# A two-stage state-space and gated-FFN kernel: first stage rebuilt in slots, PSUM split by use, half of the forward join on GpSimd

## The chip, the cores and the metric

One core of a Trainium2 chip. The metric is the device time of one launch in microseconds (us). The kernel before took 3194.62 us (median of three runs, 3192.87 to 3195.44). The engines are TensorE (PE in the profile; PEld are its weight loads), VectorE (DVE), ScalarE (ACT), GpSimd (POOL) and SyncE (SP), which here only issues transfers.

## What is computed

The input x is 16 sequences of 512 positions by 256 channels, fp32. Four residual blocks follow each other, each on a layer norm of x:

```python
x = x + attn_a(layernorm(x))   # projection to 3 x 256; two rounds: v = longconv(v, filter) * gate
x = x + ffn(layernorm(x))      # silu(x Wg) * (x Wu), then Wd; 256 -> 768 -> 256
x = x + attn_b(layernorm(x))   # input projection, 4-tap conv, step sizes, scan over 512 positions, 16 states
x = x + ffn(layernorm(x))      # the same weights again
```

The long convolution is `irfft(rfft(v, 1024) * rfft(filter, 1024))[:512]` along the positions, for each channel.

## The kernel before

After a set-up of some 50 us (weights turned, split into leading and remaining digits, filter spectra made) there are two stages with a copy of x in HBM, `x_mid`, between them. **Stage one** does the first two blocks for all 16 sequences, **stage two** the other two.

**Stage one.** A sequence (a batch in the code) passes through three parts.

- Front: load `x_in`; layer norm (`ln_moment`, GpSimd's `ln_scale`, `ln_apply`); turning by TensorE, `put_turned` on ScalarE for the leading digits and `split` on VectorE for the rest; projection in three passes of fp32r (line 435) and `put_proj`, which adds the bias (line 627).
- Convolution, twice: the positions are dealt into four residues, and each gets a small transform by matmul (`dft`, line 447). ScalarE copies two residues out of PSUM (`put_odd`, line 533), VectorE folds them with the other two (lines 112 to 116) and joins the sums into four quarters (`join`, line 121: an add, then a subtract, each 128 partitions by 1024). Four products with the filter spectra follow (line 642), then four combines of real and imaginary shares on GpSimd (line 569), the output fold (`part`, lines 650 to 655) and a second `join`; then the inverse matmuls (`idft`, line 455) and the gate (line 662).
- FFN: residual add on GpSimd (line 577), layer norm, turning, gate and up matmuls (line 471), `silu` on ScalarE (line 527), the product with up on VectorE (line 669), down (line 480) and the residual add (line 675), then the store to `x_mid`.

`stagger` writes the order by hand: one `step` holds the convolution of one sequence, the FFN of the one before and the front of the one after, and each engine has its pieces between each other in a fixed order. Even and odd sequences have one half of PSUM each (four banks, `ps[p]`), which convolution, FFN and front of that sequence share, so the banks of one part must be drained before the next part of the same sequence begins.

```python
def step(conv, done, ahead):          # VectorE, lines 688 to 714, cut
    spectrum(*conv, 0, done)          # fold, join, four products
...
    part(*conv, 0)                    # after GpSimd's combines
...
    gate(*conv, 0)
    spectrum(*conv, 1)
```

**Stage two** is a software pipeline of 32 units per sequence. In each unit VectorE scans two states for 128 inner channels (line 1388), fed by GpSimd's `drive` (line 1341) and ScalarE's `decay` (line 1210), and TensorE sums the states (line 887). All other work of four sequences at once is put at slots between the units, by the tables `PE_AT`, `ACT_AT`, `POOL_AT` and `DVE_AT`: a number from -32 to 95 per piece, whose place within the unit loop fixes each engine's program order. A piece runs when its engine reaches it and its semaphores allow. Three PSUM banks serve that work, dealt out by tables (`in_bank`, `out_bank`, `z_bank` and others), and the waits on TensorE name the last reader of each bank.

Of the kernel before, what the change touches and what calls it, by code (L numbers as in the profile page):

```python
# [22 lines left out]
P = 128  # L23
B, L, D = 16, 512, 256
TT = L // P
# [22 lines left out]
PE_AT = dict(turn0=-27, in_=(-26, -25, -25, -24, -23, -23, -23, -22), conv=(-21, -21, -18, -17), step=(-14, -11, -7, -2), b=-9,  # L48
             z=(11, 20, 27, 36), out=(38, 38, 39, 41), turn1=47, gate=(48, 50, 55, 55, 57, 57), up=(57, 59, 59, 61, 62, 62),
             down=(63, 63, 63, 65))  # L50
ACT_AT = dict(apply0=-26, turned0=-25, put_in=(-23, -22, -22, -22, -21, -21, -20, -20), put_conv=(-17, -17, -16, -14), silu=-12,
              pre=(-10, -7, -3, 2), b=-5, exp=(-9, -6, -2, 3), log=(-7, -4, -1, 4), copy=(9, 17, 25, 34), apply1=48, turned1=49,
              gate=(51, 53, 58, 58, 60, 60), silu_g=61, onep=(-9, -6, -2, 4))
# [26 lines left out]
def build(nc, a, out):  # L80

    ctx = ExitStack()
    with ctx:
# [246 lines left out]
        with work:  # L330
# [6 lines left out]

# [4 lines left out]

            quarters = sb("quarters", [P, RES, 2 * D], F32, work)

# [6 lines left out]
            ps_all = [work.enter_context(nc.psum_tensor(f"ps{p}", [P, 4, 512], F32)) for p in range(2)]  # L351
            ps = [[ps_all[p][:, n, :] for n in range(4)] for p in range(2)]

            def sems(name):
                return [sem(f"{name}{p}") for p in range(2)]

            x_loaded, x_stored = sems("x_loaded"), sems("x_mid_stored")
            ln_stats, ln_moments, ln_rstd = sems("ln_stats"), sems("ln_moments"), sems("ln_rstd")
            ln_normed, ln_turned, xt_high, xt_low = sems("ln_normed"), sems("ln_turned"), sems("xt_high"), sems("xt_low")
            proj_done, proj_put = sems("proj_done"), sems("proj_put")  # L360
            dft_done, odd_put, spec_folded, spec_joined, spec_mul, spec_summed, spec_ready = (sems("dft_done"), sems("odd_put"), sems("spec_folded"), sems("spec_joined"), sems("spec_mul"),
                                                                        sems("spec_summed"), sems("spec_ready"))
            out_folded, idft_done, gate_put, x1_ready = sems("out_folded"), sems("idft_done"), sems("gate_put"), sems("x1_ready")
            gu_done, silu_done, hid_ready = sems("gu_done"), sems("silu_done"), sems("hid_ready")
            down_done, x2_ready = sems("down_done"), sems("x2_ready")

            def later(i):

                return not isinstance(i, int) or i > 0

            def stagger(eng, front, step, ffn):

                front(0, 0)
                step((0, 0), None, (0, 1))
                with eng.Fori(0, PAIRS - 1) as i:
                    step((i, 1), (i, 0), (i + 1, 0))
                    step((i + 1, 0), (i, 1), (i + 1, 1))
                step((PAIRS - 1, 1), (PAIRS - 1, 0), None)
                ffn(PAIRS - 1, 1)
# [4 lines left out]

            block = work.enter_context(nc.Block())

            @block.sync
            def _(sp):
                def front(i, p):
                    if later(i):  # L390

                        sp.wait_ge(x1_ready[p], i * TT)

                    sp.dma_start(x_in[p][:], a["L0_attn_a_x"].rearrange("(i b) (q r) d -> b i q r d", b=2, r=RES)[p, i]).then_inc(x_loaded[p], 16)

                def ffn(i, p):
                    sp.wait_ge(x2_ready[p], i * TT + TT)
                    sp.dma_start(x_mid.rearrange("(i b) (q r) d -> b i q r d", b=2, r=RES)[p, i], x_res[p][:]).then_inc(x_stored[p], 16)

                def step(conv, done, ahead):  # L400
                    if ahead:
                        front(*ahead)
                    if done:
                        ffn(*done)

                stagger(sp, front, step, ffn)
                all_stored(sp)

            @block.tensor
            def _(pe):  # L410
                def turn(i, p, w):

                    if w == 0 and later(i):
                        pe.wait_ge(x2_ready[p], i * TT)
                    if w == 1:
                        pe.wait_ge(gate_put[p], i * 2 * TT + 2 * TT)
                    for k in range(KD):
                        for t in range(TT):
                            if k == 0:
                                pe.wait_ge(ln_normed[p], i * 2 * TT + w * TT + t + 1)  # L420
                            mm = nc.tensor.transpose(ps[p][TURNED + k][:, t * P:(t + 1) * P], x_norm[:, t, k * P:(k + 1) * P], ident[:])  # L421
                        mm.then_inc(ln_turned[p], 1)

                def project(i, p, js):
                    pe.wait_ge(xt_high[p], i * 2 * KD + KD)
                    for j in js:
                        t, half = j // 2, j % 2
                        if j >= 4:
                            pe.wait_ge(proj_put[p], i * 2 * TT + j - 3)
                        cols = slice(0, 512) if half == 0 else slice(512, E)  # L430
                        for x_part, w_part in PASSES:
                            if x_part == 1 and j == 0:
                                pe.wait_ge(xt_low[p], i * 2 * KD + KD)
                            for k in range(KD):
                                mm = nc.tensor.matmul(ps[p][j % 4][:, 0:cols.stop - cols.start], x_parts[x_part][:, k, t * P:(t + 1) * P],
                                                      wp_parts[w_part][:, k, cols], start=((x_part, w_part) == PASSES[0] and k == 0),
                                                      stop=((x_part, w_part) == PASSES[-1] and k == KD - 1))
                        mm.then_inc(proj_done[p], 1)

                def dft(i, p, s):  # L440
                    if s == 0:
                        pe.wait_ge(proj_put[p], i * 2 * TT + 2 * TT)
                    else:
                        pe.wait_ge(gate_put[p], i * 2 * TT + TT)
# [1054 lines left out]
```

## Time and profile before

| | |
|---|---|
| median of three runs | 3194.62 us (3192.87 to 3195.44) |
| the profiled execution | 3194.9 us, its span 3193.1 us |
| busy over the span | PE 86%, DVE 78%, POOL 58%, ACT 47% |
| stage one | 50 to 1127 us: PE 902.08 us busy, DVE 838.12, POOL 348.76, ACT 131.70 |
| largest lines of stage two | drive L1341 1224.1 us, scan L1388 1150.8 us (512 of them), decays L1210 662.2 us |

The profile is of one execution. A busy engine is one with an instruction in it; matmuls are pipelined, so their recorded durations overlap, and the distance from start to start tells the cost. The "releaser" of a wait is the instruction whose end let it go. Stage one repeats with a period of one sequence, and so does stage two, so that one period of each is enough to read.

### The profile page before, as it was taken

Reading aid. Unit: us, or ns where it says so; the run is one execution under the profiler, and the core shown is the slowest. Engines: PE = TensorE matmul, PEld = TensorE weight load, DVE = VectorE, ACT = ScalarE, POOL = GpSimd, SP = SyncE. Lnnn points to the kernel's source line nnn. Section 1 sums busy time; section 2 is a strip of 40 time slices with the busy share of each in tenths; the row PEclk is TensorE's granted clock in tenths of the full one; section 3 lists DMA queues with packets and bytes.
Section 4 is the critical chain, followed back from the end, with each engine's and each line's share of the span. In section 5 each row is a group of like instructions: output and inputs, shape, how many; then the busy total and the mean of one; then the engine's idle time right before and its main releaser. Section 6 shows DMA issues by size and latency. Waiting matters only on the chain. (4 is left out here: it accounts for less than half of the span.)

```text
span 3193.1 us, 38106 instructions
## 1 busy us (share of the span) xinstructions
PE 2756.6 (86%) x13124; PEld 2077.0 (65%) x13124; DVE 2497.3 (78%) x2874; ACT 1487.9 (47%) x2293; POOL 1844.0 (58%) x968
## 2 busy tenths in 40 slices
PE   3688888888888877799998899899899999989978
PEld 3577777667767635566766666666666667666666
DVE  4887887888788518987888978878878878878892
ACT  3011111111111136576676675775775776766752
POOL 0333233334333218777867777777777777777790
PEclk7799999999999888899999999999999999999999
DMA  3000000000000010110210210101101102101100
GB/s 118 7 14 20 20 13 13 20 20 13 13 20 13 7 65 28 60 54 21 74 54 21 74 54 21 73 37 38 60 18 71 54 20 74 54 20 67 54 14 14
DMA packets 58216, 120.04 MB, mean 38 GB/s; under 512 B 8001, under 2 KB 35650, under 8 KB 58050
## 3 DMA queue, kind: packets, MB, share of 16 engines
q1 hardware_dynamic: 54336, 117.88, 10.4%
q8 instruction: 91, 1.49, 0.2%
q10 hardware_dynamic: 3714, 0.05, 0.1%
q14 instruction: 75, 0.61, 0.1%
HBM read 100.62 MB, written 17.30 MB: 37 GB/s over the span
## 5 line engine op out<-in xcount | busy, mean ns | idle before, releaser
L1341 POOL TENSOR_TENSOR drive<-b_all,du 128x1024 f32<-128x1024 f32 x512 | 1224.1, 2407 | 341.6 <-DVE state L1388 338.1
L1388 DVE TENSOR_TENSOR_SCAN state<-pd,drive 128x1024 f32<-128x1024 f32 x512 | 1150.8, 2275 | 208.8 <-issue 137.0
L1210 ACT ACTIVATE pd<-delta,a_neg 128x511 f32<-128x511 f32 x1024 | 662.2, 682 | 255.3 <-DVE state L1388 254.2
L887 PE MATMUL py<-ident,state 128*128 128x128 f32 x4096 | 528.5, 279 | 106.9 <-DVE state L1388 101.0
L887 PEld LDWEIGHTS py<-ident,state 128*128 128x128 f32 x4096 | 472.5, 144 | 218.8 <-DVE state L1388 130.0
L569 POOL TENSOR_TENSOR prod<-prod 128x512 f32<-128x512 f32 x128 | 256.2, 2031 | 440.9 <-DVE prod L642 440.9
L1049 PE MATMUL pm<-xh,w_dt 128*128 128x512 f32 x512 | 241.1, 616 | 36.5 <-ACT xh L1243 36.5
L1019 PE MATMUL pm<-m_hidden,tap_diag 128*128 128x512 f32 x512 | 227.8, 592 | 0.8 <-ACT xh L1238 0.8
L527 ACT ACTIVATE gated<-ps 128x512 f32<-128x512 f32 x96 | 57.5, 599 | 319.7 <-PE ps L471 273.3
L533 ACT COPY quarters<-ps 128x512 f32<-128x512 f32 x64 | 37.5, 586 | 347.7 <-PE ps L447 347.7
L1162 PE MATMUL pm<-wd,m_hidden 128*128 128x256 f32 x768 | 175.1, 385 | 26.1 <-DVE x_back L1436 25.0
L1049 PEld LDWEIGHTS pm<-xh,w_dt 128*128 128x128 f32 x512 | 98.1, 197 | 145.5 <-issue 143.1
L642 DVE TENSOR_TENSOR prod<-quarters,spec 128x1024 f32<-128x1024 f32 x128 | 184.3, 1500 | 0.0
L1162 PEld LDWEIGHTS pm<-wd,m_hidden 128*128 128x128 f32 x768 | 145.6, 193 | 48.8 <-DVE x_back L1436 28.1
L480 PE MATMUL ps<-wd,hidden 128*128 128x256 f32 x768 | 168.5, 379 | 0.8 <-DVE hidden L669 0.8
L455 PE MATMUL ps<-quarters,dft_inv 128*128 128x256 f32 x512 | 122.7, 395 | 47.2 <-DVE quarters L121 47.2
L1019 PEld LDWEIGHTS pm<-m_hidden,tap_diag 128*128 128x128 f32 x512 | 93.3, 189 | 102.2 <-issue 100.4
L480 PEld LDWEIGHTS ps<-wd,hidden 128*128 128x128 f32 x768 | 145.8, 190 | 21.0 <-DVE hidden L669 1.2
L520 ACT CAST x_t_hi<-ps 128x512 fp32r<-128x512 f32 x64 | 35.4, 588 | 262.0 <-PE ps L421 261.9
L121 DVE TENSOR_TENSOR quarters<-fold 128x1024 f32<-128x1024 f32 x128 | 150.9, 1220 | 1.7
L1413 DVE SCALAR_TENSOR_TENSOR onep<-onep,expo 128x512 f32<-128x512 f32 x64 | 113.4, 1772 | 43.2 <-ACT onep L1263 43.2
L455 PEld LDWEIGHTS ps<-quarters,dft_inv 128*128 128x128 f32 x512 | 98.5, 197 | 67.4 <-DVE quarters L121 54.3
(168 smaller groups left out, 4905.1 us busy)
## 6 DMA issues: line engine op xcount, KB each, us to landing
b_all<-b_mid SPq DMA_DIRECT2D x128, 512.0 KB, 6.2
x_in<-in_L_attn_a_x SPq DMA_DIRECT2D x16, 512.0 KB, 3.3
x_mid<-x_res SPq DMA_DIRECT2D x16, 512.0 KB, 2.6
x_front<-x_mid SPq DMA_DIRECT2D x16, 512.0 KB, 3.9
x_back<-x_mid SPq DMA_DIRECT2D x16, 512.0 KB, 4.8
out_x<-x_back SPq DMA_DIRECT2D x16, 512.0 KB, 2.9
filt<-in_L_attn_a_filter_time SPq DMA_DIRECT2D x1, 1024.0 KB, 12.5
w_in<-in_L_attn_b_W_in SPq DMA_DIRECT2D x1, 1024.0 KB, 14.2
```

The lines of the kernel that those rows point to most:

```text
L121: nc.vector.tensor_tensor(quarters[:, 2 * h:2 * h + 2, :], sums[:, 0], sums[:, 1], op).then_inc(done, 1)
L455: mm = nc.tensor.matmul(ps[p][r][:, :D], dft_inv[:, r, cs, :], quarters[:, r, cs * D:(cs + 1) * D], start=(cs == 0), stop=(cs == 1))
L480: mm = nc.tensor.matmul(ps[p][t][:, :D], hidden[:, m, t * P:(t + 1) * P], wd[:, m, :], start=(m == 0), stop=(m == KH - 1))
L569: nc.gpsimd.tensor_tensor(at[:, :, 0:D], at[:, :, 0:D], at[:, :, D:], op).then_inc(spec_summed[p], 1)
L642: nc.vector.tensor_tensor(prod[:, r, 2 * h:2 * h + 2], quarters[:, 2 * h:2 * h + 2], spec[:, s, 2 * h:2 * h + 2, r * D:r * D + 2 * D], ALU ...
L887: mm = nc.tensor.matmul(ps_y[:, t * P:(t + 1) * P], state[u % STATES][:, j, t * P:(t + 1) * P], ident[:], start=(g == 0 and j == 0 and t = ...
L1019: mm = nc.tensor.matmul(ps[conv_bank[k]][:], tap_diag[:, k, j, :], xh_pad[:, k, j:j + L], start=(j == 0), stop=(j == TAPS - 1))
L1049: mm = nc.tensor.matmul(ps[step_bank[m]][:], w_dt[:, k, m * P:(m + 1) * P], xh[p][:, k, :], start=(k == 0), stop=(k == KI - 1))
L1162: mm = nc.tensor.matmul(ps[down_bank[t]][:, :D], hidden[:, m, t * P:(t + 1) * P], wd[:, m, :], start=(m == 0), stop=(m == KH - 1))
L1210: e = nc.scalar.activation(decay[u % 2][:, j, 1:], delta[:, k, 1:], ACT.Exp, scale=a_neg[:, k, n:n + 1])
L1341: nc.gpsimd.tensor_tensor(drive[u % DRIVES][:], b_all[:, g * GN:(g + 1) * GN, :], du[:, k, :].unsqueeze(1).to_broadcast([P, GN, L]), ALU.m ...
L1388: nc.vector.tensor_tensor_scan(state[u % STATES][:].rearrange("p g n -> p (g n)"), decay[u % 2][:].rearrange("p g n -> p (g n)"), drive[u ...
```

## The change

**Stage one** gets the scheme of stage two. There are 48 slots per sequence, four sequences are live, and tables (`PE1_AT` and so on) give each piece a slot; slot 52, say, lies 52 slots after the start of the sequence's own sweep, thus at place 4 of the next sweep. Sorted, TensorE's order in one sweep is: FFN turning; gates and ups; first inverse transform; front turning; second forward transform; projection tile 0; down 0; tiles 1 and 2; down 1; tiles 3 to 5; second inverse transform; next forward transform.

PSUM is split by use: four banks `ps_c` for the convolution, four `ps_f` for front and FFN. Pairs of 256-wide pieces (gates, down tiles, the last projection columns) share a bank and are read by one instruction of 512. The layer norm is applied by ScalarE (`scale` and `bias`), for which VectorE makes a small `shift`. The second half of the forward join moves to GpSimd (`halve`); the inverse join writes into unused columns of `prod`. The amount of matmul work is the same.

**Stage two**: slots move by one to three places, and some banks change, with the waits that belong to them.

```diff
+SLOTS = 48
+SP1_AT = dict(load=-13, store=84)
+PE1_AT = dict(turn0=-27, proj=(-22, -18, -18, -15, -12, -10), dft0=(-3, -3, -3, -1), idft0=(19, 20), dft1=(23, 23, 23, 25),
+              idft1=(40, 42), turn1=49, gate=(52, 56, 56, 58, 59, 66), up=(53, 54, 60, 62, 65, 66), down=(77, 81))
+ACT1_AT = dict(apply0=-32, turned0=-27, odd=(-3, 23), apply1=50, turned1=52, silu=(53, 55, 56, 59, 61, 63))
+POOL1_AT = dict(scale0=-28, combine=(7, 36), residual=(39, 39, 42, 47), scale1=53, halve=(6, 28))
+DVE1_AT = dict(moment=(-36, 47), shift=(-31, 50), split=(-22, 54), proj=(-18, -14, -13, -5, -4, -1), fold=(5, 27), spec0=(6, 10),
+               spec1=(29, 32), out=(16, 38), gate0=(23, 25), gate1=(46, 47), hidden=(57, 58, 61, 62, 67, 68), residual4=(83, 96))
...
+            turn_bank = ((2, 3), (0, 1))
+            proj_bank = (0, 2, 3, 1, 2, 3)
+            gate_bank = (2, 1, 2, 3, 0, 0)
+            up_bank = (3, 0, 1, 2, 3, 1)
+            down_bank = (1, 0)
+            dft_bank = ((0, 1, 2, 3), (2, 3, 0, 1))
+            idft_bank = ((0, 1), (2, 3))
...
+                def halve(b, s):
+                    n = b * ORDER + s
+                    pool.wait_ge(spec_folded, n * 5 + 5)
+                    if not (at(b, 0) and s == 0):
+                        pool.wait_ge(spec_mul, n * 4)
+                    nc.gpsimd.tensor_tensor(quarters_in[:, 2:4, :], fold[:, 0], fold[:, 1], ALU.subtract).then_inc(spec_halved, 1)
...
+                def spectrum(b, s, h):
+                    n = b * ORDER + s
+                    if h == 0:
+                        dve.wait_ge(spec_folded, n * 5 + 5)
...
+                        nc.vector.tensor_tensor(quarters_in[:, 0:2, :], fold[:, 0], fold[:, 1], ALU.add).then_inc(spec_joined, 1)
...
+                    if h == 0:
+                        dve.wait_ge(spec_joined, n + 1)
+                    else:
+                        dve.wait_ge(spec_halved, n + 1)
+                    for r in range(2):
+                        nc.vector.tensor_tensor(prod[:, r, 2 * h:2 * h + 2], quarters_in[:, 2 * h:2 * h + 2],
+                                                spec[:, s, 2 * h:2 * h + 2, r * D:r * D + 2 * D], ALU.mult).then_inc(spec_mul, 1)
...
+                def gate_x(b, p, s, q):
+                    dve.wait_ge(idft_done, b * 4 + s * 2 + q + 1)
...
+                    nc.vector.tensor_tensor(proj[p][:, 2 * q:2 * q + 2, 0:D], ps_c[idft_bank[s][q]][:].rearrange("p (t n) -> p t n", t=2),
+                                            proj[p][:, 2 * q:2 * q + 2, (s + 1) * D:(s + 2) * D], ALU.mult).then_inc(gate_put, 1)
```

ScalarE's normalisation, and in stage two the slots and banks (of the tables, the entries that move):

```diff
+                    for t in range(TT):
+                        nc.scalar.activation(x_norm[:, t, :], x[:, t, :], ACT.Identity, scale=moments[p][:, w, t, 2:3],
+                                             bias=shift[p][:, w, t, :]).then_inc(ln_normed[w], 1)
...
-             z=(11, 20, 27, 36), out=(38, 38, 39, 41), turn1=47, gate=(48, 50, 55, 55, 57, 57), up=(57, 59, 59, 61, 62, 62),
-             down=(63, 63, 63, 65))
+             z=(10, 20, 27, 36), out=(38, 38, 38, 41), turn1=47, gate=(48, 50, 55, 55, 56, 56), up=(57, 59, 59, 61, 62, 62),
+             down=(63, 63, 63, 67))
...
-POOL_AT = dict(scale0=-28, fix=(-5, -2, 0, 6), du=(-1, 0, 6, 11), scale1=45, gate_y=(18, 28, 34, 40))
+POOL_AT = dict(scale0=-29, fix=(-5, -3, 0, 7), du=(-2, -2, 9, 14), scale1=47, gate_y=(21, 28, 32, 40))
...
-DVE_AT = dict(moment0=-32, shift0=-28, pads=-28, delta=(-6, -3, 1, 7), skip=(12, 23, 30, 38), residual=(39, 39, 41, 42), moment1=43,
-              shift1=45, hidden=(61, 61, 62, 62, 63, 63), residual4=(66, 68, 68, 68), lost=(-9, -6, -2, 3), split=(-26, 49))
+DVE_AT = dict(moment0=-32, shift0=-30, pads=-25, delta=(-6, -3, 1, 10), skip=(11, 21, 30, 38), residual=(39, 40, 41, 43), moment1=44,
+              shift1=45, hidden=(61, 61, 62, 62, 63, 63), residual4=(66, 68, 69, 69), lost=(-9, -6, -2, 3), split=(-26, 49))
...
-            out_bank = (1, 2, 1, 2)
-            in_bank = (0, 2, 0, 1, 0, 1, 2, 0)
+            out_bank = (1, 2, 0, 2)
+            in_bank = (1, 2, 0, 1, 0, 1, 2, 1)
...
-            z_bank = (1, 2, 1, 1)
+            z_bank = (0, 2, 1, 1)
```

## Rows read from the trace of the kernel before

**Rows 1.** Busy time by stretch: length, then PE, PEld, DVE, ACT, POOL (instructions), clock.

```profile
447.37:511.60 64.23, 56.03 (x249) 45.76 (x249) 52.05 (x93) 8.18 (x14) 21.92 (x14) 0.95 0.04 16
2066.00:2188.87 122.87, 112.48 (x570) 81.42 (x569) 101.70 (x86) 83.22 (x127) 93.42 (x47) 1.00 0.14 48
```

**Rows 2.** Line 577, the residual add of stage one: ns min/median/max, first and last start.

```profile
L577 POOL TENSOR_TENSOR x_res<-x_in,proj x64: 722/730/745, 125.0 to 1086.0; 128x256 f32<-128x256 f32 x64
```

**Rows 3.** Timeline of TensorE in stage one: start, us, line, operation, tiles [idle before].

```profile
454.30 1.64 PE L421 MATMUL ps<-ident,x_norm 128*128 128x128 f32 x8
...
462.14 0.62 PE L471 MATMUL ps<-x_t_hi,wu_hi 128*128 128x512 f32 x2
...
463.50 0.62 PE L471 MATMUL ps<-x_t_hi,wg_hi 128*128 128x512 f32 x2
...
481.11 3.61 PE L447 MATMUL ps<-proj,dft_fwd 128*128 128x256 f32 x16
484.56 10.52 PE L480 MATMUL ps<-wd,hidden 128*128 128x256 f32 x48
497.77 1.97 PE L421 MATMUL ps<-ident,x_norm 128*128 128x128 f32 x8 [2.68 <-DVE x_res L675]
500.41 1.22 PE L435 MATMUL ps<-wp_hi,x_t_hi 128*128 128x512 f32 x2 [0.68 <-ACT x_t_hi L520]
...
504.42 0.65 PE L435 MATMUL ps<-wp_hi,x_t_hi 128*128 128x512 f32 x2
...
506.53 3.62 PE L455 MATMUL ps<-quarters,dft_inv 128*128 128x256 f32 x16
509.80 0.81 PE L435 MATMUL ps<-wp_hi,x_t_hi 128*128 128x512 f32 x2
```

**Rows 4.** Busy time by stretch, as in rows 1, behind two pauses of TensorE.

```profile
497.37:499.37 2.00, 1.60 (x8) 1.57 (x8) 0.34 (x2) 0.45 (x1) 1.37 (x2) 0.56 0.33 133
2119.00:2125.00 6.00, 3.94 (x17) 2.41 (x16) 3.48 (x2) 5.95 (x6) 6.00 (x3) 1.00 0.00 0
```

**Rows 5.** Timeline of VectorE in stage one, as in rows 3.

```profile
450.45 1.40 DVE L605 BATCH_NORM_STATS2 stats<-x_res 128x6 f32<-128x256 f32 x4
...
453.74 1.38 DVE L613 TENSOR_SCALAR x_norm<-x_res,moments 128x256 f32<-128x256 f32 x4 [1.14 <-POOL moments L107]
...
484.76 0.69 DVE L112 TENSOR_TENSOR fold<-ps,quarters 128x512 f32<-128x512 f32 x1 [2.76 <-PE ps L447]
...
487.35 2.36 DVE L121 TENSOR_TENSOR quarters<-fold 128x1024 f32<-128x1024 f32 x2
489.62 6.76 DVE L642 TENSOR_TENSOR prod<-quarters,spec 128x1024 f32<-128x1024 f32 x4
...
501.00 1.22 DVE L650 TENSOR_TENSOR fold<-prod 128x1024 f32<-128x1024 f32 x1
...
503.52 2.36 DVE L121 TENSOR_TENSOR quarters<-fold 128x1024 f32<-128x1024 f32 x2
```

**Rows 6.** GpSimd: two lines of all the run, and the timeline at a convolution.

```profile
L1341 POOL TENSOR_TENSOR drive<-b_all,du x512: 2336/2367/2825, 1193.0 to 3113.3; 128x1024 f32<-128x1024 f32 x171
...
L569 POOL TENSOR_TENSOR prod<-prod x128: 1259/2177/4483, 81.3 to 1073.8; 128x512 f32<-128x512 f32 x128
...
490.92 7.81 POOL L569 TENSOR_TENSOR prod<-prod 128x512 f32<-128x512 f32 x4 [17.84 <-DVE prod L642]
```

**Rows 7.** Groups of ScalarE's instructions in stage two: busy us, mean ns, idle before.

```profile
L1223 ACT ACTIVATE m_norm<-x_back,m_shift,m_moments 128x256 f32<-128x256 f32 x4 | 2.1, 588 | 0.0
```

**Rows 8.** Timelines of TensorE and VectorE in one sample of stage two.

```profile
2074.32 1.99 PE L1081 MATMUL pm<-w_out,z_silu 128*128 128x256 f32 x8
...
2089.66 0.42 DVE L1427 TENSOR_TENSOR x_back<-pm,x_back 128x256 f32<-128x256 f32 x1 [4.35 <-PE pm L1083]
...
2123.09 3.67 PE L1049 MATMUL pm<-xh,w_dt 128*128 128x512 f32 x8 [2.06 <-ACT xh L1243]
...
2182.05 2.86 PE L1162 MATMUL pm<-wd,m_hidden 128*128 128x256 f32 x12 [1.71 <-DVE x_back L1436]
```

More of the change, by code:

```diff
@@ L360, in build @@
[L360 to L379, printed above, removed]
+            shift = two("shift", [P, 2, TT, 1])
@@ L388, in _, with part @@
             def _(sp):
[L389 to L406, printed above, removed]
+                src = a["L0_attn_a_x"].rearrange("b (q r) d -> b q r d", r=RES)
+                dst = x_mid.rearrange("b (q r) d -> b q r d", r=RES)
+                def part(b, p, half, s):
+                    if s == SP1_AT["load"]:
+                        if not at(b, 0) and not at(b, 1):
+                            sp.wait_ge(x1_ready, (b - 1) * TT)
+                        sp.dma_start(x_in[p][:], src[b]).then_inc(x_loaded[p], 16)
+                    if s == SP1_AT["store"]:
+                        sp.wait_ge(x2_ready, b * 2 + 2)
+                        sp.dma_start(dst[b], x_res[p][:]).then_inc(x_stored[p], 16)
+                pipeline(sp, part)
                 all_stored(sp)
@@ L512, in _, with part @@
-                stagger(pe, front, step, ffn)
+                    mm.then_inc(down_done, 1)
+                def part(b, p, half, s):
+                    for q in range(2):
+                        if s == PE1_AT["down"][q]:
+                            down(b, q)
+                    if s == PE1_AT["turn1"]:
+                        turn(b, 1)
+                    for m in range(KH):
+                        if s == PE1_AT["gate"][m]:
+                            gate(b, m)
+                        if s == PE1_AT["up"][m]:
+                            up(b, m)
+                    for o in range(ORDER):
+                        for n in range(RES):
+                            if s == PE1_AT["dft%d" % o][n]:
+                                dft(b, p, o, n)
+                        for q in range(2):
+                            if s == PE1_AT["idft%d" % o][q]:
+                                idft(b, o, q)
+                    if s == PE1_AT["turn0"]:
+                        turn(b, 0)
+                    for j in range(6):
+                        if s == PE1_AT["proj"][j]:
+                            project(b, j)
@@ L553, in _ @@
                 nc.scalar.preload_act_table_set("silu_and_others")
-                stagger(act, front, step, ffn)
+                pipeline(act, part)
                 all_stored(act)
@@ new lines, in part @@
+                def part(b, p, half, s):
+                    for o in range(ORDER):
+                        if s == POOL1_AT["halve"][o]:
+                            halve(b, o)
+                        if s == POOL1_AT["combine"][o]:
+                            combine(b, o)
+                    for t in range(TT):
+                        if s == POOL1_AT["residual"][t]:
+                            residual(b, p, half, t)
+                    if s == POOL1_AT["scale1"]:
+                        ln_scale(b, p, 1)
+                    if s == POOL1_AT["scale0"]:
+                        ln_scale(b, p, 0)
```

651 lines of the change are left out of this document (396 added, 255 removed).

## The prediction

> **What bounds the kernel now.** The busy time by stretch comes first, to see which engine is full [rows 1]. In one batch of stage one (64.23 us) TensorE is busy for 56.03, VectorE for 52.05, GpSimd for 21.92, ScalarE for 8.18. So two engines are nearly full and neither is entirely. In one sample of stage two (122.87 us) TensorE has 112.48, VectorE 101.70. The row of the residual add gives the pace of stage one [rows 2]: from 125.0 to 1086.0 lie 15 batches, 64.07 us each.
>
> Next comes TensorE's order in time, to price its work by start-to-start spacings, since recorded durations overlap [rows 3]. One time tile of the projection: 504.42 to 506.53, 2.11 us; four make 8.44. A forward transform 481.11 to 484.56, 3.45, twice 6.90. An inverse one 506.53 to 509.80, 3.27, twice 6.54. One gate or up tile: 462.14 to 463.50 is 1.36, twelve make 16.3. Down 10.52, two rounds of transposes at 1.64 make 3.3. Sum: 52.0 us per batch, and the change alters none of it. The other 12 us of the period are pauses and slow matmuls. The largest pause is 2.68 us, for VectorE's FFN residual add [rows 3]; behind it the granted clock is at 0.56 of full [rows 4], the lower level, 1.2 GHz, coming in, and the same six pieces of the projection take 500.41 to 504.42, 4.01 us in place of 2.11.
>
> Last, VectorE and GpSimd around the convolution [rows 5, 6], for the latency of its chain: fold, join, four products, GpSimd's four combines, partial output, second join, inverse transform, gate. VectorE does all that in program order with FFN and projection work in fixed places between. That fixed order, in one PSUM half per batch, makes the pauses. Stage one is set by waits between two nearly full engines, not by one engine.
>
> **The change, part by part.**
>
> *VectorE's load.* Removed: the second half of the forward join, one 128x1024 add, 1.18 (a pair is 2.36 in one row, 2.27 by starts), twice a batch, 2.3; the normalisations, two times 1.37, 2.7 [rows 5]. Pairing the gates, FFN residuals and last projection columns into 512-wide instructions saves about 0.1 a pair; two small shifts cost 0.4. VectorE goes from 52 to 47 us. ScalarE gets eight normalisations of 0.588 [rows 7], 4.7 us, on an engine busy for 8.18 of 64: hidden, except in one place below. GpSimd gets two halves of 128x1024; the nearest row is the drive product of that size, 2.37 [rows 6]: 21.9 becomes 26.6. The DMAs stay one load and one store per batch; the store now stands behind the next load in SyncE's queue, and the load waits only for residual adds that are a whole batch old.
>
> *The lock between VectorE and GpSimd.* A combine is 1.26 alone, but the median is 2.18 and the longest 4.48 [rows 6]; the four products are 6.76 with GpSimd at work, where the same size is 1.18 each in the join [rows 5]. From the join's start (487.35) to the end of the last combine (490.92 plus 7.81) is 11.4, about what the parts add to: 2.3 + 4.7 + 5.0. The two engines take turns, they don't overlap. So I add the parts: one join half 1.14, the moved half 2.37, products 4.6, combines 5.0: 13.1 us from the end of the fold to the last combine, against 11.4 now. The move frees VectorE and makes the chain longer. If they ran side by side, GpSimd alone would set the end, 2.4 + 5.0 = 7.4.
> The Trainium skill says this too (SBUF — State Buffer, "Who interferes with whom"): a VectorE instruction with two SBUF inputs and a GpSimd instruction that reads SBUF exclude each other for their whole length. By that rule, which the stretched combines bear out, the chain is 13.1; without it the period below would be 0.4 us shorter, 6 us in the whole run.
>
> *TensorE's pauses in the new order*, sorted from the slot tables; each step is priced from rows 3, 5, 6 and 7.
> (a) Behind the second inverse transform TensorE has only the next batch's forward transform (3.45), then the FFN's transposes (1.64), then the gates. The gates need: gate product 0.7 (512 wide, as the first fold step), two residual adds 1.5 [rows 2], last statistics and merge 1.15 (450.45 to the scale before 453.74), GpSimd's scale with its hand-off 1.14 (VectorE does two queued instructions of 0.6 in it), shift 0.2, four normalisations on ScalarE 2.05 (0.7 more than on VectorE), the second transposes 0.95, the copy 0.68 (the wait in the row at 500.41). Sum 8.4, less 5.1 of TensorE's work: pause 3.3.
> (b) Before the second inverse transform TensorE has the projection 8.44 and down 10.52, 18.96. The chain: fold 2.59, 13.1, partial output 2.52, first join half 1.18: 19.4. Pause 0.4.
> (c) Before the first inverse transform stand the gates, 8.4 + 16.3 = 24.7 after the start of (a). The chain: the fold ends near 7.3 (queued behind the shift), plus 13.1, 20.4; but VectorE's output step is queued behind the fourth hidden product, which needs the ninth gate or up tile, 8.4 + 9 x 1.36 + 0.7 = 21.3; plus 3.7 is 25.0. Pause 0.3.
> (d) The last transform waits for a gate, 0.7; the next batch's transposes (1.64) stand there: nothing.
> Pauses 4.0. Draining and refilling around them is about 1.5: now the busy time is 56.03 for 52.0 of work, of which some 2.5 is the slow clock behind the 2.68 pause (1.9 on the six pieces, the rest around them). Period 52.0 + 4.0 + 1.5 = **57.5 us**. Bounds: 54 (the pause of (a) and most refills gone), 64 (every gain eaten).
>
> Over 15 periods: 15 x (64.07 - 57.5) = 98.5 us. The first batch and the last FFN run almost alone before and after: the longer ScalarE step and chain cost some 4, the shorter work on VectorE returns about as much: 0, bounds -8 to +8.
>
> *Stage two* is the same work in slightly moved slots and banks. A down tile goes two slots later, where TensorE now pauses 1.71 for a residual add; the last output residual goes one later, where VectorE pauses 4.35 [rows 8]. Most that could come back: 1.71 plus one scan of 2.2 (1150.8 us over 512 scans), near 4 us a batch, 62 us. But these pauses lie where the other engine is full, and the pause of 2.06 for ScalarE stays. On the other side, a third output tile now stands in the slot of the first two, ahead of that slot's successors; a tile is 2.0 [rows 8], and if the scans come that much later in each batch it costs 32 us. I take a gain of 0.5 a batch, 8 us, nearest to none because the amount of work is unchanged.
>
> Sum against the profiled execution, 3194.9 (span 3193.1): 3194.9 - 98.5 - 8 = 3088.4, say 3088. The median of the runs, 3194.62, is the same for this purpose.
>
> **The rivals.**
> 1. *The clock falls at pause (a).* For it: the 2.68 pause brought the lower level [rows 3, 4], and (a) is 3.3 us of waiting with thin transposes in the middle. Against: a pause of 2.06 in stage two [rows 8] stands in a stretch at clock 1.00 [rows 4], and (a) falls into pieces under 2 us. Price: the same 2.5 of matmul time, on the path through the gates. Period 60.0: 15 x 4.07 = 61, so 3194.9 - 61 - 8 = 3126.
> 2. *Slower: the clock stays low through the FFN.* Place: gate and up tiles, now 1.36 each, become 2.6 (the factor 4.01 to 2.11). All twelve slow add 14.7, period 72.2; 15 x 8.1 = 122 more, less 8: 3309. It decides from the sixth slow tile on, since 6 x 1.23 is over the 6.6 us gained. Against it: today full speed is back at 504.42, under 7 us after the pause [rows 3].
> 3. *Stage two gains all its pauses*: 62 in place of 8, 3034.
> 4. *Stage two loses 2.0 a batch* to the third tile in one slot: 3088 + 8 + 32 = 3128.
> 5. *No change: VectorE's fixed order again makes every step of the chain wait for one filler.* Ten steps at 0.6 is 6 us, period 63.5: 3194.9 - 8.5 = 3186 or a little more.
>
> **How the numbers follow.** Forecast 0.45; rivals 0.27, 0.07, 0.10, 0.06, 0.05. The range takes in rivals 1, 3 (nearly) and 4 and a period of 55 to 62: 3035 to 3165. Rival 2, rival 5 and the outer ends are left out. Faster by over 0.2% (6.4 us, about what a measurement of this kernel can tell from no change): the forecast, 1, 3, 4 and part of 5, 0.89. Within it 0.03. Slower 0.08.
>
> **What would show it.** Residual adds of stage one 57 to 58 us apart; stage two at 122 to 123 us a batch. TensorE's largest pause before the FFN's transposes and gates, for ScalarE's normalisation. The moved half between 2.4 and 4.5 us long, and 13 us from fold to last combine. If the gates take 1.36 a tile behind pause (a), rival 1 is out; if the largest pause stands before an inverse transform, my sum for the chain is too short. A period above 62, or a stage two that moves by more than 40 us, makes the prediction wrong.

## The result, and the profile after

The changed kernel takes 3080.01 us (median of four runs, 3078.23 to 3084.18), beside 3195.03 for the kernel before in the same comparison: ratio 0.9642, 95% interval 0.9625 to 0.9659. The span of the profiled execution went from 3193.1 to 3082.4 us, 110.7 less. Stage one, taken to the first load of stage two, ends 64.3 us earlier (1062.80 us for 1127.06), and the rest is 46.4 shorter.

The total lies 8 us from the predicted 3088, but that is luck: two misses cancel in it. Stage one gave 64 in place of 98.5, stage two 46 in place of 8.

First the residual add of stage one, as in [rows 2].

```profile
L749 POOL TENSOR_TENSOR x_res<-x_in,proj x64: 721/726/734, 128.2 to 1021.6; 128x256 f32<-128x256 f32 x64
```

From first to last are 15 periods of 59.56 us; before it was 64.07, predicted 57.5. (The row runs from the first add of the first sequence to the fourth add of the last. From first add to first add the periods are 59.36 and, before, 63.77: each figure read from this row is 0.2 to 0.3 too long, and the differences hardly change.) Then the busy time by stretch, one period of each stage, with the columns of [rows 1].

```profile
546.00:605.56 59.56, 55.26 (x249) 45.56 (x247) 49.51 (x76) 12.24 (x22) 24.97 (x16) 0.94 0.05 18
1741.14:1861.00 119.86, 112.88 (x570) 82.98 (x569) 99.08 (x86) 82.56 (x127) 94.91 (x47) 0.99 0.14 50
```

VectorE is at 49.5 in a period (predicted 47), GpSimd at 25.0 (26.6), and TensorE is still busy for 55.3, for 52.0 us of work: the clock is at 0.94 here. A sequence of stage two takes 119.9 us where it took 122.9.

The timeline of TensorE shows where the clock went, and the three pauses that the prediction priced.

```profile
543.53 3.62 PE L545 MATMUL pc<-proj,dft_fwd 128*128 128x256 f32 x16
549.21 0.33 PE L466 MATMUL pf<-ident,x_norm 128*128 128x128 f32 x1 [2.07 <-ACT x_norm L683]
...
550.69 0.77 PE L466 MATMUL pf<-ident,x_norm 128*128 128x128 f32 x5 [0.16 <-ACT x_norm L683]
552.18 1.22 PE L590 MATMUL pf<-x_t_hi,wg_hi 128*128 128x512 f32 x2 [0.72 <-ACT x_t_hi L689]
553.20 1.05 PE L590 MATMUL pf<-x_t_hi,wg_lo 128*128 128x512 f32 x2
554.05 1.05 PE L590 MATMUL pf<-x_t_lo,wg_hi 128*128 128x512 f32 x2
...
558.27 0.62 PE L613 MATMUL pf<-x_t_hi,wu_lo 128*128 128x512 f32 x2
558.73 0.62 PE L613 MATMUL pf<-x_t_lo,wu_hi 128*128 128x512 f32 x2
...
572.49 3.69 PE L564 MATMUL pc<-prod,dft_inv 128*128 128x256 f32 x16 [0.63 <-DVE prod L839]
...
599.87 3.69 PE L564 MATMUL pc<-prod,dft_inv 128*128 128x256 f32 x16 [0.39 <-DVE prod L839]
```

From the forward transform to the first gate are 8.65 us (552.18 less 543.53): pause (a), predicted as 8.4 for the same stretch. The pauses before the inverse transforms are 0.63 and 0.39, predicted 0.3 and 0.4. But a pair of gate matmuls now takes 0.85 from start to start (553.20 to 554.05), where it takes 0.46 from 558.27 on (to 558.73). The busy time by stretch, of 2 us each, puts the granted clock beside it.

```profile
550.00:552.00 2.00, 1.13 (x7) 0.67 (x6) 1.43 (x4) 1.58 (x4) 0.74 (x1) 0.84 0.88 274
552.00:554.00 2.00, 1.82 (x4) 1.49 (x5) 2.00 (x3) 0.12 (x1) 1.63 (x1) 0.50 0.30 121
...
558.00:560.00 2.00, 2.00 (x10) 1.65 (x9) 0.40 (x1) 0.00 (x0) 1.49 (x2) 0.95 0.00 0
```

The clock stands at 0.50, the lower level of 1.2 GHz, from 552 to 558: seven pairs start in 6.09 us (552.18 to 558.27) that at 0.455 each would take 3.2. This is the prediction's rival 1. Not every sequence has it so long: in the one whose first residual add is at 484.4 only three pairs are slow (493.82 to 496.54), and it lasts 58.4 us, where those with seven last 59.3 to 60.0.

The chain of the convolution, on VectorE and then on GpSimd:

```profile
582.92 0.42 DVE L124 TENSOR_TENSOR fold<-pc,quarters_in 128x256 f32<-128x256 f32 x1
583.37 1.22 DVE L813 TENSOR_TENSOR quarters_in<-fold 128x1024 f32<-128x1024 f32 x1
584.63 4.39 DVE L822 TENSOR_TENSOR prod<-quarters_in,spec 128x1024 f32<-128x1024 f32 x2
...
589.54 3.91 DVE L822 TENSOR_TENSOR prod<-quarters_in,spec 128x1024 f32<-128x1024 f32 x2
```

```profile
583.50 3.30 POOL L736 TENSOR_TENSOR quarters_in<-fold 128x1024 f32<-128x1024 f32 x1 [15.01 <-DVE fold L124]
587.97 7.87 POOL L743 TENSOR_TENSOR prod<-prod 128x512 f32<-128x512 f32 x4 [1.16 <-DVE prod L822]
```

From the end of the fold (583.34) to the end of the last combine (595.84) are 12.5 us, predicted 13.1. The moved half takes 3.30, with VectorE's half and the first product standing beside it.

### The profile page after: what moved, and what is told of

Read it like the earlier page. It is cut to its first block and busy times, and to the rows that moved or that the text cites. A ratio compares the mean times of both kernels' runs of the same rounds, so it can differ in the third digit from the quotient of the medians.

```text
span 3082.4 us, 38599 instructions
## 1 busy us (share of the span) xinstructions
PE 2739.2 (89%) x13124; PEld 2084.5 (68%) x13124; DVE 2416.1 (78%) x2618; ACT 1545.3 (50%) x2421; POOL 1924.3 (62%) x1000
## 5 line engine op out<-in xcount | busy, mean ns | idle before, releaser
L736 POOL TENSOR_TENSOR quarters_in<-fold 128x1024 f32<-128x1024 f32 x32 | 92.0, 2876 | 307.8 <-DVE fold L124 307.8
L697 ACT COPY quarters_in<-pc 128x512 f32<-128x512 f32 x64 | 37.5, 586 | 422.2 <-PE pc L545 422.2
L822 DVE TENSOR_TENSOR prod<-quarters_in,spec 128x1024 f32<-128x1024 f32 x128 | 211.9, 1696 | 3.0
L703 ACT ACTIVATE gated<-pf 128x512 f32<-128x512 f32 x96 | 57.5, 599 | 232.4 <-PE pf L590 169.9
L633 PE MATMUL pf<-wd,hidden 128*128 128x256 f32 x768 | 170.7, 379 | 0.9 <-DVE hidden L855 0.9
L564 PE MATMUL pc<-prod,dft_inv 128*128 128x256 f32 x512 | 123.4, 396 | 43.4 <-DVE prod L839 43.4
L633 PEld LDWEIGHTS pf<-wd,hidden 128*128 128x128 f32 x768 | 145.6, 190 | 22.0 <-DVE hidden L855 1.3
L564 PEld LDWEIGHTS pc<-prod,dft_inv 128*128 128x128 f32 x512 | 98.4, 197 | 65.8 <-issue 52.7
L1267 PE MATMUL pm<-w_out,z_silu 128*128 128x256 f32 x512 | 124.6, 386 | 0.8 <-DVE xh L1608 0.8
L749 POOL TENSOR_TENSOR x_res<-x_in,proj 128x256 f32<-128x256 f32 x64 | 45.1, 726 | 117.0 <-DVE proj L849 117.0
```

The lines of the kernel that those rows point to most:

```text
L564: mm = nc.tensor.matmul(ps_c[idft_bank[s][q]][:, h * D:(h + 1) * D], dft_inv[:, r, cs, :], prod[:, cs, r, D:], start=(cs == 0), stop=(cs = ...
L633: mm = nc.tensor.matmul(ps_f[down_bank[q]][:, h * D:(h + 1) * D], hidden[:, m, t * P:(t + 1) * P], wd[:, m, :], start=(m == 0), stop=(m == ...
L822: nc.vector.tensor_tensor(prod[:, r, 2 * h:2 * h + 2], quarters_in[:, 2 * h:2 * h + 2], spec[:, s, 2 * h:2 * h + 2, r * D:r * D + 2 * D], ...
L1267: nc.tensor.matmul(ps[out_bank[t]][:, :D], z_silu[p][:, k, t * P:(t + 1) * P], w_out[:, k, :], start=(k == 0), stop=False)
```

## The experiments

Each ratio is against the kernel before on the same chip; the changed kernel has 0.9642. 0.001 is 3.2 us.

**Do the two parts add up?** e1 has the new stage one with the tables, banks and waits of the old stage two.

```diff
-PE_AT = dict(turn0=-27, in_=(-26, -25, -25, -24, -23, -23, -23, -22), conv=(-21, -21, -19, -17), step=(-14, -11, -7, -2), b=-9,
+PE_AT = dict(turn0=-27, in_=(-26, -25, -25, -24, -23, -23, -23, -22), conv=(-21, -21, -18, -17), step=(-14, -11, -7, -2), b=-9,
...
```

> The changed stage one with the slots and banks of stage two as before. Theory from the two profiles: stage one is worth 64 us, stage two 46, and they add up, so 3080 + 46 = 3126 us, with a sequence of stage two at 122.9 us again. Rival (stage two is faster because of what stage one leaves behind, for example the clock): 3080 to 3090.

Measured 3130.89 us, ratio 0.9797 (0.9781 to 0.9814), residual adds 59.53 apart, output stores of stage two 122.9 apart. So stage two is worth 0.0155, 49 us, against 46 in the profile, and no effect of one stage on the other shows beyond what the intervals leave open (some 5 us).

**Is it the clock?** e2 gives TensorE four matmuls, whose result is overwritten, in place of the largest pause.

```diff
+                def keep_busy(b):
...
+                    for n in range(FILL):
+                        nc.tensor.matmul(ps_f[gate_bank[0]][:, 0:2 * NBIN], dft_fwd[:, 0, 0, :], dft_fwd[:, 0, :, :], start=True, stop=True)
...
+                        keep_busy(b)
```

> Four matmuls of 128x256 whose result is overwritten by the first gate stand in TensorE's pause ahead of the FFN's transposes, 1.7 us of work in a pause of 2.07 us. Theory (the pause lets the granted clock fall, and the first six pairs of gate and up matmuls at 0.85 us in place of 0.46 cost 2.4 us on the path): clock at 1.00 there, period of stage one 59.3 to about 56.8, total 3080 - 15 x 2.5 = 3042 us. Rival (the slow pairs are hidden, the path goes through VectorE): clock up, period 59, total 3075 to 3085. Rival (the clock falls all the same): nothing changes, 3080 to 3085.

Measured 3064.0, ratio 0.9585 (0.9569 to 0.9601), 58.37 per sequence: 1.2 less, about half of the 2.5 expected. TensorE in two sequences that follow each other:

```profile
539.35 0.33 PE L467 MATMUL pf<-ident,x_norm 128*128 128x128 f32 x1 [0.34 <-ACT x_norm L693]
...
542.31 1.11 PE L591 MATMUL pf<-x_t_hi,wg_hi 128*128 128x512 f32 x2 [0.73 <-ACT x_t_hi L699]
543.22 1.05 PE L591 MATMUL pf<-x_t_hi,wg_lo 128*128 128x512 f32 x2
...
598.16 0.73 PE L467 MATMUL pf<-ident,x_norm 128*128 128x128 f32 x2 [0.51 <-ACT x_norm L693]
...
601.03 0.73 PE L591 MATMUL pf<-x_t_hi,wg_hi 128*128 128x512 f32 x2 [0.73 <-ACT x_t_hi L699]
601.60 0.63 PE L591 MATMUL pf<-x_t_hi,wg_lo 128*128 128x512 f32 x2
```

With the large pause down to 0.34 the first sequence still falls to slow gates, and the next, with about the same gaps, does not. So the long pause is not all of the cause. What is left between it and the gates are the thin transposes, with the short waits in and behind them. e5 therefore fills those as well, and has five matmuls in place of four in the large pause.

```diff
+                            if w == 1 and k == 0 and t < TT - 1:
+                                fill(1, 1)
...
+                    if w == 1:
+                        fill(3, 1)
...
+                    fill(FILL, 2)
```

> As the changed kernel, with the pause filled more densely: five matmuls of 128x256 ahead of the FFN's transposes, one of 128x128 behind each of the first three transposes and three behind the last. With four matmuls the clock stayed up in every second sequence only, and the period alternated between 57.2 us (clock up) and 58.8 (clock down). Theory (the low clock is what my sum of 57.5 us left out): clock up in every sequence, period 57.2, total 3080 - 15 x 2.3 = 3045 us. Rival (the alternation has another cause): period 58 and total about 3060 again.

Measured 3051.46, ratio 0.9556 (0.9543 to 0.9569). Residual adds, and the busy time of a stretch of some six periods:

```profile
L766 POOL TENSOR_TENSOR x_res<-x_in,proj x64: 720/726/732, 128.1 to 990.7; 128x256 f32<-128x256 f32 x64
```

```profile
253.00:613.00 360.00, 352.12 (x1689) 294.98 (x1687) 313.35 (x481) 76.99 (x138) 160.23 (x102) 1.00 0.05 18
```

57.51 us per sequence (57.29 from first add to first add), at clock 1.00 throughout this stretch. This is the predicted period, reached only where the clock stays up. The clock costs the change 2.05 a sequence; rival 1 had priced it at 2.5.

**What is the moved half worth?** e3 gives it back to VectorE, in the new slots.

```diff
-                        if s == POOL1_AT["halve"][o]:
-                            halve(b, o)
...
+                    if h == 0:
+                        nc.vector.tensor_tensor(quarters_in[:, 2:4, :], fold[:, 0], fold[:, 1], ALU.subtract).then_inc(spec_halved, 1)
```

> Both halves of the forward join on VectorE again, the rest as changed; the second half stands behind the first two products. Theory (the lock makes the moved half lengthen the chain from fold to last combine by 1.2 us, and VectorE has room): chain of the second convolution 13 to 12 us, TensorE's pause of 0.4 before the second inverse transform goes, period 59.3 to 58.9, total 3070 to 3082 us. Rival (VectorE's load sets the period, so the 2.3 us per batch come back): 3080 + 16 x 2.3 = 3117 us.

Measured 3064.9, ratio 0.959 (0.9574 to 0.9606), 58.37 per sequence: faster than with the move. Pause (b) is gone (line 564 starts at 587.21 without a wait), but the timeline of TensorE shows something else too.

```profile
541.30 1.22 PE L590 MATMUL pf<-x_t_hi,wg_hi 128*128 128x512 f32 x2 [0.73 <-ACT x_t_hi L689]
542.33 1.05 PE L590 MATMUL pf<-x_t_hi,wg_lo 128*128 128x512 f32 x2
543.18 1.05 PE L590 MATMUL pf<-x_t_lo,wg_hi 128*128 128x512 f32 x2
544.03 0.81 PE L613 MATMUL pf<-x_t_hi,wu_hi 128*128 128x512 f32 x2
544.68 0.63 PE L613 MATMUL pf<-x_t_hi,wu_lo 128*128 128x512 f32 x2
```

The slow stretch ends after three pairs and part of a fourth, not after seven; in the changed kernel a sequence with three slow pairs also takes 58.4. So e3 does not price the move. e6 does: e3's edit upon e5, where the clock is up in both.

> The densely filled pause and both halves of the forward join on VectorE; against the run with the filled pause alone it shows what the moved half does where the clock doesn't differ. Theory (lock; the chain is shorter by 1.2 us, of which TensorE's pause of 0.4 before the second inverse transform is on the path): period 0.4 to 0.8 us shorter, 56.6, total 3033 to 3040 us. Rival (VectorE's load): period 2.3 longer, about 3080. Rival (the gain of 15 us in the run without filling was only a shorter slow spell of the clock): no difference, 3045.

Measured 3048.27, ratio 0.9546 (0.9532 to 0.956), beside 0.9556 for e5; 57.52 per sequence beside 57.51. In this order the moved half neither gains nor costs anything that the intervals (some 6 us for the two together) would show. e3's gain per sequence was mostly the shorter slow stretch, so far as these runs tell. e6 and e5 both beat both kernels, and can't be told apart.

**What would the move alone have done to the kernel before?** e8 adds only that to it.

```diff
-                    join(quarters, fold, spec_joined[p])
+                    nc.vector.tensor_tensor(quarters[:, 0:2, :], fold[:, 0], fold[:, 1], ALU.add).then_inc(spec_joined[p], 1)
...
+                    nc.gpsimd.tensor_tensor(quarters[:, 2:4, :], fold[:, 0], fold[:, 1], ALU.subtract).then_inc(spec_halved[p], 1)
```

> The kernel before, and of the change only the second half of the forward join on GpSimd. Theory (lock): VectorE has 1.14 us less per convolution, the chain from fold to last combine becomes 1.2 longer, 12.6 us; period 64.1 within 0.7 either way, 3185 to 3206 us. Rival (VectorE's load sets the period): 64.1 - 2.3 = 61.8, total 3160 us.

Measured 3262.13, ratio 1.0206 (1.0192 to 1.022), 68.37 per sequence: 4.3 slower, which neither side expected. Timelines of VectorE and of GpSimd:

```profile
484.65 2.43 DVE L641 TENSOR_TENSOR quarters<-fold 128x1024 f32<-128x1024 f32 x1
```

```profile
483.62 2.37 POOL L567 TENSOR_TENSOR quarters<-fold 128x1024 f32<-128x1024 f32 x1 [3.96 <-DVE fold L116]
```

GpSimd's half runs until 485.99, and VectorE's half, 1.22 in the changed kernel (583.37), takes 2.43, as much as both halves before [rows 5, 2.36]. VectorE wins nothing, the hidden products behind come later, and TensorE waits 3.56 for them (1.23 in the kernel before, at 466.24); behind that wait its matmuls are slow, a second time in a sequence:

```profile
494.56 1.22 PE L472 MATMUL ps<-x_t_hi,wu_hi 128*128 128x512 f32 x2 [3.56 <-DVE hidden L675]
495.58 1.05 PE L472 MATMUL ps<-x_t_hi,wu_lo 128*128 128x512 f32 x2
```

The granted clock is 0.50 from 494 to 498. Over eight sequences TensorE's waits for VectorE's residual add, hidden product and second join grow from 43.0 to 59.6 us, 2.1 of the 4.3 a sequence; the rest is left to the second slow stretch.

**Is the normalisation on ScalarE the price of pause (a)?** e4 returns the FFN's four normalisations to VectorE; e7 does the same with the join half on VectorE and the pauses filled (four matmuls in the large one, where e6 has five).

```diff
-                    if s == ACT1_AT["apply1"]:
-                        ln_apply(b, x_res[p], p, 1)
...
+                        nc.vector.tensor_scalar(x_norm[:, t, :], x[:, t, :], moments[p][:, 1, t, 0:1], moments[p][:, 1, t, 2:3],
+                                                ALU.subtract, ALU.mult).then_inc(ln_normed[1], 1)
```

> The FFN's normalisation on VectorE again (four instructions of 0.33 us by starts, ScalarE's four are 0.5), without the small shift. Theory: TensorE's pause is some 0.5 us shorter and the transposes follow each other faster, so the gates start about 1.1 us earlier: period 58.2, total about 3063 us, and if the pause is then short enough for the clock to stay up, another 2.4 us per batch: 3027 us. Rival (the next fold, which now stands 1.4 us later on VectorE, is on the path): 3080 to 3100 us.

> In addition the FFN's normalisation on VectorE again. Theory: the stretch from the second inverse transform to the first gate is 1 us shorter, period 55.8, total 3025 us, the fastest so far. Rival (the fold behind it on VectorE is on the path now): 3040 to 3050.

e4: 3070.15, ratio 0.9607 (0.9591 to 0.9623), 58.85 per sequence, with some sequences at full clock behind the pause and some not, so inconclusive on the price. e7: 3050.21, ratio 0.9553 (0.954 to 0.9566), 57.84 per sequence, no better than e6. With the clock up, the place of the normalisation is worth nothing that these runs can tell; the expected 3025 was wrong.

**What in stage two gave 49 us?** Four runs undo one group of entries each in the changed kernel. Not undone by any of them are the banks, some other slots of TensorE and VectorE, and ScalarE's table (`ACT_AT`), of which fourteen entries move by one place as well, though the lines shown of the change leave them out.

```diff
-             down=(63, 63, 63, 67))
+             down=(63, 63, 63, 65))
```

> The change with one entry undone: the last down tile of stage two back from slot 67 to 65. The changed kernel takes 3080, a sequence of stage two 119.9 us in it and 122.9 in the kernel before. Theory 1 (TensorE's pause of 1.71 for the residual add in front of that tile [rows 8] was paid in full): the pause returns, 1.5 to 1.9 a sequence, 16 of them, 24 to 30 us: stage two 121.6 a sequence, 3107. Theory 2 (the gain is the output residual's): the pause returns, but takes the place of another in the same sequence; 119.9, 3080. Rival: the gain is spread over many entries, this one is worth 5 to 15 us: 3085 to 3095.

```diff
-DVE_AT = dict(moment0=-32, shift0=-30, pads=-25, delta=(-6, -3, 1, 10), skip=(11, 21, 30, 38), residual=(39, 40, 41, 43), moment1=44,
+DVE_AT = dict(moment0=-32, shift0=-30, pads=-25, delta=(-6, -3, 1, 10), skip=(11, 21, 30, 38), residual=(39, 39, 41, 42), moment1=43,
```

> The change with one row of VectorE's table undone in stage two: output residuals at 39, 39, 41, 42 in place of 39, 40, 41, 43, and the statistics behind them at 43 in place of 44. Theory 2 (VectorE's pauses of 1.86 and 4.35 for output tiles [rows 8] were the cost): they return, and a scan of 2.2 comes later by as much in each sequence: 16 times 2.2 is 35 us, stage two 122.1 a sequence, 3115. Theory 1 (the gain is the down tile's): VectorE's pauses return and cost nothing, as TensorE sets the end: 3080. Rival: spread, 3085 to 3095.

```diff
-             z=(10, 20, 27, 36), out=(38, 38, 38, 41), turn1=47, gate=(48, 50, 55, 55, 56, 56), up=(57, 59, 59, 61, 62, 62),
+             z=(10, 20, 27, 36), out=(38, 38, 39, 41), turn1=47, gate=(48, 50, 55, 55, 56, 56), up=(57, 59, 59, 61, 62, 62),
```

> The change with one entry undone: the third output tile of stage two back from slot 38 to 39, so that the scans' sums of one unit stand ahead of it again. Theory: the tile in the earlier slot is what the output residuals need; without it VectorE waits for the third tile, up to 2.0 a sequence, 32 us: 3112. My prediction's rival 4 said the opposite, that three tiles in one slot cost 2.0 a sequence: then this run is at 3048. Rival: the tile is 2 us early or late in a queue that has slack there: 3080 within 5.

```diff
-POOL_AT = dict(scale0=-29, fix=(-5, -3, 0, 7), du=(-2, -2, 9, 14), scale1=47, gate_y=(21, 28, 32, 40))
-DVE_AT = dict(moment0=-32, shift0=-30, pads=-25, delta=(-6, -3, 1, 10), skip=(11, 21, 30, 38), residual=(39, 40, 41, 43), moment1=44,
+POOL_AT = dict(scale0=-29, fix=(-5, -2, 0, 6), du=(-1, 0, 6, 11), scale1=47, gate_y=(18, 28, 34, 40))
+DVE_AT = dict(moment0=-32, shift0=-30, pads=-25, delta=(-6, -3, 1, 7), skip=(11, 21, 30, 38), residual=(39, 40, 41, 43), moment1=44,
```

> The change with the feeding of the scans undone: GpSimd's pieces of the step sizes and gates (fix, du, gate of the output) and VectorE's last delta at the slots of the kernel before. Theory: the gain of stage two lies at the residual adds and down tile alone; 3080 within 5. Rival: these pieces carry the rest of the 49 us; whatever the runs with the down tile, the residuals and the output tile leave over appears here, 10 to 30 us: 3090 to 3110, and VectorE's waits for GpSimd's drive grow in the trace.

| undone | us | ratio (interval) | against the change |
|---|---|---|---|
| e9, down tile | 3082.08 | 0.9639 (0.9623 to 0.9655) | none |
| e10, output residuals | 3102.62 | 0.9704 (0.9688 to 0.972) | +0.0062, 20 us |
| e11, output tile | 3081.56 | 0.9642 (0.9626 to 0.9658) | none |
| e12, feeding of the scans | 3124.08 | 0.9774 (0.9758 to 0.979) | +0.0132, 42 us |

The two entries whose pauses the prediction named on TensorE's side, the down tile (gain) and the output tile (rival 4), cost nothing when undone alone. The residuals carry a part. Their groups by line in the changed kernel and in e10 (busy us, mean ns, idle before and its releaser):

```profile
L1613 DVE TENSOR_TENSOR x_back<-pm,x_back 128x256 f32<-128x256 f32 x64 | 25.6, 400 | 8.9 <-PE pm L1269 8.9
```

```profile
L1613 DVE TENSOR_TENSOR x_back<-pm,x_back 128x256 f32<-128x256 f32 x64 | 26.4, 412 | 96.6 <-PE pm L1269 96.6
```

VectorE's waits for output tiles go from 8.9 to 96.6 us. But most of these 88 us is not paid: over some ten sequences its waits for ScalarE's decays shrink from 74.2 to 12.8 us in turn, and those of line 1608 for TensorE from 40.9 to 3.8. What reaches the end shows on TensorE, at the matmuls of the step sizes (line 1230): one sequence of the changed kernel, then two of e10 that follow each other, and e10's busy time by stretch behind the last.

```profile
1794.76 3.67 PE L1230 MATMUL pm<-xh,w_dt 128*128 128x512 f32 x8 [1.63 <-ACT xh L1429]
```

```profile
1798.34 3.67 PE L1230 MATMUL pm<-xh,w_dt 128*128 128x512 f32 x8 [2.11 <-ACT xh L1429]
...
1918.69 5.37 PE L1230 MATMUL pm<-xh,w_dt 128*128 128x512 f32 x8 [2.18 <-ACT xh L1429]
```

```profile
1920.00:1923.00 3.00, 3.00 (x5) 1.21 (x4) 0.00 (x0) 2.97 (x5) 1.79 (x1) 0.54 0.00 0
```

The wait for `xh` is 0.5 longer, and in five of the twelve sequences from 1380 to 2830 us the clock falls behind it and the same eight matmuls take 1.7 longer. By the loads of `x_front`, e10's sequences without that fall last 120.3 to 120.6 us and those with it 121.3 to 121.7, where the changed kernel has 119.8 to 120.1. So a good part of the 20 us is the clock again. How the earlier residual makes `xh` late has not been followed.

The most is with the feeding, which the prediction did not price at all. TensorE's waits of one sequence, changed kernel first, then e12:

```profile
1849.34 2.84 PE L1063 MATMUL py<-ident,state 128*128 128x128 f32 x24 [0.95 <-ACT y_t L1463]
```

```profile
1759.49 0.70 PE L1267 MATMUL pm<-w_out,z_silu 128*128 128x256 f32 x2 [0.63 <-POOL z_silu L1547]
...
1865.36 2.84 PE L1063 MATMUL py<-ident,state 128*128 128x128 f32 x24 [2.88 <-ACT y_t L1463]
```

1.93 more before line 1063 and 0.63 before line 1267 are 2.56, of the 2.75 by which a sequence is longer (1877.01 less 1754.40 between stores, 122.61, against 119.86). The copy `y_t` is late on ScalarE because it stands behind two decays (line 1396), which wait for a scan. ScalarE in the changed kernel, then in e12:

```profile
1847.48 1.30 ACT L1396 ACTIVATE pd<-delta,a_neg 128x511 f32<-128x511 f32 x2 [3.12 <-DVE state L1574]
```

```profile
1863.49 1.30 ACT L1396 ACTIVATE pd<-delta,a_neg 128x511 f32<-128x511 f32 x2 [5.05 <-DVE state L1574]
1864.73 0.58 ACT L1463 COPY y_t<-py 128x512 f32<-128x512 f32 x1
```

The scan is late because of tiny statistics ahead of it on VectorE. Timeline of VectorE in the changed kernel, then in e12, and GpSimd's in e12:

```profile
1843.17 1.41 DVE L104 TENSOR_TENSOR m_merged<-m_stats 128x4 f32<-128x4 f32 x1
1844.50 0.15 DVE L105 SCALAR_TENSOR_TENSOR m_merged<-m_stats 128x4 f32<-128x4 f32 x1
...
1845.15 2.29 DVE L1574 TENSOR_TENSOR_SCAN state<-pd,drive 128x1024 f32<-128x1024 f32 x1
```

```profile
1857.25 1.10 DVE L104 TENSOR_TENSOR m_merged<-m_stats 128x4 f32<-128x4 f32 x1
1858.27 2.39 DVE L105 SCALAR_TENSOR_TENSOR m_merged<-m_stats 128x4 f32<-128x4 f32 x1
...
1861.17 2.29 DVE L1574 TENSOR_TENSOR_SCAN state<-pd,drive 128x1024 f32<-128x1024 f32 x1
```

```profile
1858.28 2.35 POOL L1527 TENSOR_TENSOR drive<-b_all,du 128x1024 f32<-128x1024 f32 x1
```

An add of 128x4 elements that takes 0.15 us takes 2.39 where GpSimd's `drive` of 2.35 starts with it and ends with it. From line 104 to the scan are 1.98 in the one and 3.92 in the other: the 1.94 that TensorE waits in the end. The changed kernel is not free of such holds: the 1.41 of line 104 is one, and in the next sequence line 105 takes 2.37. But there too the way to the scan is 2.96, and 4.96 in e12, and TensorE's wait for `y_t` is 1.16 and 3.17. The kernel before has e12's pattern, 1.05 for the first statistic (at 2172.73), and for the second:

```profile
2173.70 2.40 DVE L97 SCALAR_TENSOR_TENSOR m_merged<-m_stats 128x4 f32<-128x4 f32 x1
```

From the first statistic to the scan are 3.88 there. TensorE then waits for the residual add that VectorE does two scans later, the pause of 1.71 in [rows 8], and not for `y_t`. So these holds may be what stood behind that pause, and e9 may cost nothing because the feeding had removed them; no run shows it. Which of the entries of e12 brings the drive to that place is not told apart. The undone groups sum to 62 us, more than the 49 of the whole, so they are not independent.

## Why the prediction was right in its total and wrong in two steps

The total came out right by luck. By the signs that it named itself the prediction missed: the adds of stage one lie 59.6 us apart and not 57 to 58, a sequence of stage two takes 119.9 and not 122 to 123, and stage two moved by 46, more than the 40 us that were to make the prediction wrong.

- *TensorE's 52.0 us of work and pauses of 4.0 give 57.5.* Right, under a condition that did not hold: 57.51 in e5, with the clock up. Pause (a) was 8.65 for 8.4 by the same stretch, (b) 0.39 for 0.4, (c) 0.63 for 0.3; together 4.6 for 4.0, so that about 0.9 of the 1.5 for draining was needed.
- *The clock stays up at pause (a).* **This step failed.** The forecast leaned on a pause of 2.06 in stage two at clock 1.00 [rows 4, 8] and on (a) falling into pieces. It fell into pieces, none over 2.07, and the clock fell. Around this pause stood short transposes with more waits between, and e5 shows that filling all of it keeps the clock up. But the pause of stage two was no safe measure either: in e10 pauses of 2.10 to 2.20 between the same wide matmuls brought the lower clock in five of twelve sequences, a 2.12 among them, while one of 2.20 did not. What decides stays open. Rival 1 had the mechanism, and nearly the size: a period of 60.0 for 59.56.
- *Start and tail cost nothing.* 15 periods at 4.51 less are 67.7, and stage one came 64.3 earlier: 3.4 lost, within the bounds of 8.
- *The lock, chain 13.1.* 12.5 measured; not side by side (7.4). The moved half was thought to free VectorE: VectorE fell only to 49.5, not 47, as its own half and products are stretched while GpSimd runs (8.3 for the four products, 6.76 before). So "the move frees VectorE" did not hold: e6 finds no worth in this order, e8 a loss of 66 us in the old one.
- *Stage two gains 8.* **Mis-sized**, 46 to 49 measured. The step said that pauses on VectorE and TensorE "lie where the other engine is full"; e10 refutes it for the residuals, which cost 20 us when undone. And it priced only pieces that move on TensorE and VectorE; the feeding of the scans, 42 us when undone alone, had no term. The amount of work is unchanged, but when VectorE and GpSimd meet is not.
- *The other rivals.* Rival 3, all the pauses of stage two for 62 us, was the nearer one there, though the down tile that it counted on gave nothing when undone alone. No slow clock past the seventh pair; the third output tile costs nothing that shows (e11); and the period is not near 63.5.

The Trainium skill (SBUF — State Buffer, "Who interferes with whom") says that of two instructions that want the shared pair of ports, the first to issue holds it for its whole length and the other blocks. The trace agrees, also for a tiny VectorE instruction: 2.39 us for 128x4 elements beside a drive of 2.35.

## What to carry to other kernels

A pause on TensorE is priced by its length plus what the clock does behind it, and a pause cut up by thin matmuls may still lower it; a few matmuls whose result nobody reads, put into waits that exist anyway, gave 28 us here. Moving work from VectorE to GpSimd freed little VectorE time in the one order and none in the other, as the two take turns: look at what runs on either beside the moved piece before counting it as gain. When a table of slots moves, price who meets whom on VectorE and GpSimd, not only who waits on the full engine: here undoing such moves took back 42 of a stage's 49 us.

## What was not expected of the hardware

- The granted clock fell to 0.50 for some 6 us behind waits of 2.07, 0.16 to 0.17 three times and 0.72 with eight thin transposes between them, though a pause of 2.06 between wide matmuls left it at 1.00 [rows 4, 8]. In e10, at that same place, pauses of 2.10 to 2.20 left it there seven times and brought it down five times.
- With the first of these waits filled down to 0.34, it fell in one sequence and not in the next. And the same pause was followed by seven slow pairs in most sequences of the changed kernel, by three in a few of them, and by three to four in e3. What decides between them is not settled.
- A 128x4 VectorE instruction was held for 2.39 us by one GpSimd instruction, and that delay passed a scan, two decays and a copy, to appear as 1.93 us of TensorE waiting.
